# A state-space layer inside an eight-layer kernel: one 33-row product, softplus split between two engines, gates moved, the output product in three passes

## What was changed

The change rewrites M2 outside its state loop.

- **Convolution:** the multiplication by the first tap moves from DVE to ACT.
- **x product:** PE makes one product of 33 rows for each chunk and batch. DVE copies the 33 rows out by batch; a second product with a 33 x 128 matrix whose last row is one (`dt_row`) spreads delta to all partitions.
- **Softplus:** ACT takes the absolute value, with the scale and bias of the argument, and then the exponential. DVE's list is put in another order, chunk 0 running ahead of chunk 1.
- **z of the second half** is projected during the first softplus, copied by ACT to the free convolution buffers `m_in`, and gets its SiLU in place when the last decay is done.
- **First-half gate:** POOL multiplies by it, behind the state loop of the first half; before, DVE did.
- **First state of a half:** ACT scales token tiles 0 to 3 and DVE tiles 4 to 7 (before, ACT 0 to 6, DVE 7). The first turn-back stands ahead of `open_sums`.
- **Output product:** it sums into banks 4 to 7, opened with zeros, in three passes: chunks 0 and 1, then 2, then 3.

```diff
                 for c in range(CT2):
                     pe.wait_ge(s_u, c + 1)
                 for b in range(BATCH):
-                        src = u2[:, c, b * SEQ:(b + 1) * SEQ]
-                        pe.matmul(bank[2 + b], dtT[:, c, :], src, start=(c == 0), stop=(c == CT2 - 1))
-                        mm = pe.matmul(bank[b][0:2 * STATE], bcT[:, c], src, start=(c == 0), stop=(c == CT2 - 1))
-                mm.then_inc(s_ssm_mm, 1)
+                        mm = pe.matmul(bank[b][0:XROWS], xpT[:, c], u2[:, c, b * SEQ:(b + 1) * SEQ], start=(c == 0), stop=(c == CT2 - 1))
...
+                for b in range(BATCH):
+                    pe.wait_ge(s_bc, b + 1)
+                    pe.matmul(bank[2 + b], dt_row[:], bcd[:, b * SEQ:(b + 1) * SEQ], start=True, stop=True).then_inc(s_ssm_mm, 1)
...
+                for c in range(2):
+                    project(CT2 + 2 + c, 4 + 2 * c, s_z_mm)
...
                 for half in range(2):
...
                     for c in range(2):
+                        pe.wait_ge(s_sz, 2 * half + c + 1)
                         turn_input(half, c)
-                    if half:
-                        pe.wait_ge(s_y5, 2)
+                for c in range(2):
+                        turn_back(half, 0, c)
                 for c in range(4):
                         open_sums(c)
-                    for c in range(2):
-                        turn_back(half, 0, c)
...
-                    for c in range(2):
-                        project(CT2 + 2 * half + c, 4 + 2 * c, s_z_mm)
+                    if half == 0:
+                    for c in range(2):
+                            project(CT2 + c, 4 + 2 * c, s_z_mm)
...
+                for c in range(4):
+                    open_sums(4 + c)
+                pe.wait_ge(s_y5, 4)
+                out_product((0, 1), False)
+                pe.wait_ge(s_y5, 7)
+                out_product((2,), False)
                 pe.wait_ge(s_y5, 8)
-                token_major(outT, u2, 0, CT2, s_o5_mm)
+                out_product((3,), True)
```

On POOL, between the two state loops:

```diff
                 for half in range(2):
                     states(pool, half, state)
+                    if half == 0:
+                        pool.wait_ge(s_y5, 2)
+                        for c in range(2):
+                            pool.wait_ge(s_sz, 2 + c + 1)
+                            pool.tensor_tensor(u2[:, c], u2[:, c], sz2[:, c], ALU.mult).then_inc(s_y5, 1)
```

On ACT, in the convolution and at the head of a half:

```diff
                         act.copy(xi2[c % 2][:, :, TAPS - 1:], psum[:, 4 + 2 * (c % 2):6 + 2 * (c % 2), :]).then_inc(s_in, 1)
+                        act.wait_ge(s_in, 2 * c + 1)
+                        act.mul(u2[:, c].rearrange("p (b s) -> p b s", b=BATCH), xi2[c % 2][:, :, 0:SEQ], conv_w[:, c, 0:1]).then_inc(s_in, 1)
...
+                        act.activation(du2[:, c], dt_raw[:], ACT.Abs, scale=col_b("L2_attn_dt_w", m), bias=col_b("L2_attn_dt_b", m)
+                                       ).then_inc(s_sp_fn, 1)
+                        act.wait_ge(s_sp_fn, 6 * half + 2 * c + 1)
+                        act.activation(du2[:, c], du2[:, c], ACT.Exp, scale=-1.0).then_inc(s_sp_fn, 1)
...
+                    copy_input(half, 0)
+                    decay_of(half, 0, 0)
+                    copy_input(half, 1)
+                    act.wait_ge(s_bc, BATCH + 1)
                     scale_input(half, 0, 0)
-                    scale_input(half, 0, 1)
+                    decay_of(half, 0, 1)
                     scale_input(half, 1, 0)
```

More of the change, by code:

```diff
@@ L477, in build, with scaled @@
         SCALED = TT - 1
+        def scaled(half, n, b):
+            return 2 * (STATE * half + n) + b + 1 - half - (n > 0)
         s_scan = sem("m2_state_ready")
@@ L1516, in state_space2, with out_product @@
                     pe.wait_ge(s_scan, 2 * STATE * (half + 1))
-                    for c in range(2):
-                        project(CT2 + 2 * half + c, 4 + 2 * c, s_z_mm)
+                    if half == 0:
+                        for c in range(2):
+                            project(CT2 + c, 4 + 2 * c, s_z_mm)
+                def out_product(ks, last):
+                    for j in range(TT):
+                        for k in ks:
+                            mm = pe.matmul(bank[4 + j // 2][:, (j % 2) * DM:(j % 2 + 1) * DM], u2[:, k, j * P:(j + 1) * P],
+                                           outT[:, k, :], start=False, stop=True, skip_group_check=True)
+                        if last and j % 2:
+                            mm.then_inc(s_o5_mm, 1)
+                for c in range(4):
[4 more added lines that the diff above has]
+                out_product((2,), False)
                 pe.wait_ge(s_y5, 8)
-                token_major(outT, u2, 0, CT2, s_o5_mm)
+                out_product((3,), True)
             def ternary2():
@@ L1957, in scale_input @@
                     if n == 0:
-                        act.wait_ge(s_duT, DUT_0 + 4 * half + 2 + b + 1)
+                        act.wait_ge(s_duT, DUT_0 + 4 * half + 3)
+                    elif n == 1 and b == 1:
+                        act.wait_ge(s_duT, DUT_0 + 4 * half + 4)
                     elif n > 1 and b == 0:
@@ L1970, in copy_input @@
                                  bank[4 + 2 * c + b].rearrange("p (j d) -> p j d", j=ST)).then_inc(s_duT, 1)
-                def gate_z(half):
+                for half in range(2):
+                    act.wait_ge(s_sp_arg, 1)
+                    for c in range(2):
+                        m = 2 * half + c
+                        act.activation(du2[:, c], dt_raw[:], ACT.Abs, scale=col_b("L2_attn_dt_w", m), bias=col_b("L2_attn_dt_b", m)
+                                       ).then_inc(s_sp_fn, 1)
+                        act.wait_ge(s_sp_fn, 6 * half + 2 * c + 1)
+                        act.activation(du2[:, c], du2[:, c], ACT.Exp, scale=-1.0).then_inc(s_sp_fn, 1)
+                    for c in range(2):
+                        act.wait_ge(s_sp_arg, 1 + 2 * half + c + 1)
+                        if half:
+                            act.wait_ge(s_hc, 2 * STATE - 1 + c)
+                        act.activation(tmp2[1][:, c], tmp2[0][:, c], ACT.Ln).then_inc(s_sp_fn, 1)
@@ L1973, in gate_z @@
                     for c in range(2):
                         act.wait_ge(s_z_mm, 2 * half + c + 1)
[L1975 to L1982, removed]
[L1983 to L1990 removed]
+                        z = psum[:, 4 + 2 * c:6 + 2 * c, :]
@@ L1991, in state_space2 @@
+                        if half:
+                            act.activation(sz2[:, c].rearrange("p (b s) -> p b s", b=BATCH), z, ACT.Silu).then_inc(s_sz, 1)
+                        else:
+                            act.copy(xi2[c][:, :, 0:SEQ], z).then_inc(s_sz, 1)
+                    copy_input(half, 0)
+                    decay_of(half, 0, 0)
+                    copy_input(half, 1)
+                    act.wait_ge(s_bc, BATCH + 1)
                     scale_input(half, 0, 0)
-                    scale_input(half, 0, 1)
+                    decay_of(half, 0, 1)
@@ L2002, in state_space2 @@
                             scale_input(half, n + 2, 0)
-                gate_z(1)
+                for c in range(2):
+                    act.wait_ge(s_sz, c + 1)
+                    act.activation(xi2[c][:, :, 0:SEQ], xi2[c][:, :, 0:SEQ], ACT.Silu).then_inc(s_sz, 1)
             def attention3():
```

127 lines of the change are left out of this document (69 added, 58 removed).

## The program it belongs to

```
xn = x * rsqrt(mean(x * x) + EPS) * norm_w
x_inner, z = split(xn @ in_proj_w.T)             # 512 channels each
xc = silu(conv(x_inner, 4 taps) + conv_b)        # u below
x_ssm = xc @ x_proj_w.T                          # 33 columns: B (16), C (16), delta (1)
dt = softplus(x_ssm[..., -1:] * dt_w[:, 0] + dt_b)
A = -exp(A_log)
h = exp(dt * A) * h + dt * u * B                 # for each of 16 states, along 512 steps
y = sum over the states of h * C + D_param * u
out = (y * silu(z)) @ out_proj_w.T + residual
```

## Where the time went without the edit

| | us |
|---|---|
| median of 3 runs | 1772.1 (1771.44 to 1772.18) |
| time of the profiled execution | 1774.03 |
| its span, first to last instruction | 1771.7 |
| PE busy | 1577.6 (89% of the span) |
| DVE busy | 989.2 (56%) |
| ACT busy | 613.2 (35%) |
| POOL busy | 308.8 (17%) |

### One profiled run, no edit

How to read it: one execution, slowest core, us unless ns; L and a number is a source line. 1 busy time by engine, 2 the same in 40 slices (tenths; PEclk the granted TensorE clock), 3 DMA queues, 4 the chain that set the end, 5 groups by cost and what they waited for, 6 DMA issues and landing times. The chain is left out here.

```text
span 1771.7 us, 20293 instructions
## 1 busy us (share of the span) xinstructions
PE 1577.6 (89%) x7447; PEld 1049.4 (59%) x7447; DVE 989.2 (56%) x1821; ACT 613.2 (35%) x1189; POOL 308.8 (17%) x217
## 2 busy tenths in 40 slices
PE   7899999999899767989885859899888899988998
PEld 3366676668666523565774335455565555555887
DVE  4566666640422689343441779999335677745444
ACT  0033333320121221202220369799143355543222
POOL 1000000000210300103003229668373000000000
PEclk9999999999899879989997869989989999999999
DMA  5200000400421400013543012222000233101112
GB/s 167 71 19 13 12 18 12 107 23 0 132 94 58 137 0 1 1 48 117 183 141 106 12 37 102 77 70 97 16 0 6 59 100 103 31 1 37 59 59 61
DMA packets 94429, 105.73 MB, mean 60 GB/s; under 512 B 13926, under 2 KB 78042, under 8 KB 94223
## 3 DMA queue, kind: packets, MB, share of 16 engines
q1 hardware_dynamic: 91278, 96.39, 17.9%
q0 software_dynamic: 3072, 8.30, 1.5%
HBM read 83.65 MB, written 14.81 MB: 56 GB/s over the span
## 5 line engine op out<-in xcount | busy, mean ns | idle before, releaser
L949 POOL TENSOR_TENSOR m_state_c<-m_state,m_c 128x1024 f32<-128x1024 f32 x64 | 152.0, 2377 | 100.3 <-DVE m_state L2610 82.9
L2610 DVE TENSOR_TENSOR_SCAN m_state<-m_decay,psum 128x512 f32<-128x512 f32 x128 | 149.0, 1207 | 14.9 <-POOL m_state_c L949 9.6
L2721 DVE TENSOR_REDUCE a_max_pieces<-psum 128x4 f32<-128x512 f32 (+2 forms) x176 | 107.7, 639 | 53.1 <-PE psum L1609 30.5
L2019 ACT ACTIVATE a_probT<-psum 128x512 f32<-128x512 f32 (+1 forms) x176 | 97.4, 559 | 90.4 <-PE psum L1636 86.9
L1491 PE MATMUL psum<-m_state_c,ident 128*128 128x512 f32 x256 | 122.7, 602 | 2.3 <-POOL m_state_c L949 2.3
L1032 PE MATMUL psum<-ones_bf,ident_bf 128*128 128x512 bf16 x399 | 99.7, 409 | 22.1 <-DVE var_eps L2105 4.9
L897 POOL TENSOR_TENSOR rstd<-var_eps,half_neg 128x4 f32<-128x4 f32 x18 | 20.2, 1121 | 440.4 <-DVE var_eps L2105 440.2
L1962 ACT ACTIVATE m_b_inputT<-m_dtuT,m_bcT 128x256 f32<-128x256 f32 x224 | 95.3, 496 | 2.4 <-PE psum L1483 2.2
L2325 DVE TENSOR_TENSOR f_h<-f_silu,psum 128x512 f32<-128x512 f32 (+1 forms) x46 | 31.5, 686 | 100.4 <-ACT f_silu L1799 99.7
L1606 PE MATMUL psum<-a_k_stack,a_q_stack 96*128 96x512 f32 (+1 forms) x176 | 82.5, 473 | 4.8 <-DMA a_k_stack<-a_k_low 4.3
L1032 PEld LDWEIGHTS psum<-ones_bf,ident_bf 128*128 128x128 bf16 x399 | 40.5, 104 | 76.9 <-issue 13.1
(11 more groups left out here) (402 smaller groups left out, 3294.3 us busy)
## 6 DMA issues: line engine op xcount, KB each, us to landing
f_fc<-in_L_ffn_fc_w_dram SPq DMA_DIRECT2D x16, 1024.0 KB, 7.8
m_c<-m_c_rows SPq DMA_DIRECT2D x32, 512.0 KB, 3.6
f_share<-f_share_rows SPq DMA_DIRECT2D x32, 256.0 KB, 3.2
f_out_rows<-f_out SPq DMA_DIRECT2D x16, 256.0 KB, 2.3
f_slot_rows<-f_out SPq DMA_DIRECT2D x1, 2560.0 KB, 9.6
f_rows_in<-f_slot_rows SPq DMA_DIRECT2D x10, 256.0 KB, 3.1
wq<-in_L_attn_Wq_dram SPq DMA_DIRECT2D x16, 128.0 KB, 2.1
wkv<-in_L_attn_Wk_dram SPq DMA_DIRECT2D x16, 128.0 KB, 2.2
```

The source lines that it names most:

```text
L949: pool.tensor_tensor(hc2[c][:], h2[c][:], c_wide[v][:].rearrange("p (b s) -> p b s", b=BATCH), ALU.mult).then_inc(s_hc, 1)
L2019: act.activation(probT3[n % 2][:, PROB3[i]:PROB3[i] + wide], bank[TURNED3[at % 3]][:, 0:wide], ACT.Exp).then_inc(s_exp3, 1)
L2610: ins = dve.tensor_tensor_scan(h2[c][:, b], dec2[c][:, b], bank[4 + 2 * c + b], 0.0, ALU.mult, ALU.add)
L2721: dve.tensor_reduce(max_of3[n % 2][:, int(diagonal), t_, heads[0]:heads[-1] + 1], o, AX.X, ALU.max).then_inc(s_max3, 1)
```

## On the chip

Faster: a run takes 0.74% less time than it did.

The changed kernel takes 1757.2 us (median of five runs, 1754.43 to 1762.51) against 1771.4; the ratio is 0.9926 (95% interval 0.9907 to 0.9945), 14.2 us less. The forecast was 1758.0, range 1753 to 1763. Run again beside the last experiments it had a ratio of 0.9919 (0.9904 to 0.9934). Its profiled execution took 1759.76 us, with a span of 1756.9.

A forecast was written before the change was run, and what follows sets the result against it. M2 outside its state loop was taken as bound by no one engine, with four places setting the end. First half 5.8, gap 0 and tail 8.3 sum to 14.1 us, taking the median from 1772.1 to 1758.0; range 1753 to 1763.

The forecast's parts named there:

- First half: From the convolution to the first scan: first scan at 1043.4 instead of 1049.27, 5.8 us gained.
- x product's end: End of the x product near 1019.1 instead of 1024.15 us, a gain of 5.0.
- from delta complete to the second product with u: First softplus: 1021.55 to 1036.5, from 3.5 us on ACT and 11.4 on DVE; 15.6 before.
- from there to the first scan: Turning, copies, scalings and turning back ahead of the first scan: 6.9 us against 7.14 before.
- the pass for the absolute value: ACT's added pass in the softplus, priced as the exponential at 1.1 us.
- the convolution: Convolution with DVE still setting the pace: last SiLU done at 1017.15 instead of 1018.65, 1.5 us sooner.
- x product: Eight products of 1.02 us instead of sixteen, so PE catches up before the last chunk: 5.0 us gained.
- The rival of the falling clock: PE idles between x product chunks and runs partly at half clock; delta 2.2 us later, 11.9 gained, 1760.2; chance 0.24.
- Gap: Between the halves' scans: gain 0 (0.5 to -0.4), as POOL's gates hold up DVE's scalings.
- the rival without the hold: Between the halves, POOL's gates do not hold DVE's scalings: 3.9 us more, 18.0 gained, 1754.1; chance 0.17.
- Tail: After the last state: z's move and output product in passes gain 8.6 us by rows, taken as 8.3.
- the 0.3 taken off for what had no row: Tail: 8.6 lowered to 8.3 because opening the banks and the pass order have no row of their own.

The follow-up runs named there:

- the last experiments: Changed kernel plus late POOL gates, early exponential table load and PE kept busy in the first softplus (ratio 0.9882), then also before the second half's turning back (0.9881).
- PE filled: Changed kernel with first tap on DVE, plus nine unused matmuls behind the second and third x product chunks: first scan 47.26 us, ratio 0.9932.
- both experiments: Changed kernel with the first half's gates back on DVE (gap 22.50 us, ratio 0.9908), or on POOL behind DVE's scalings (gap 20.99, ratio 0.9896).
- the late gates: Changed kernel with POOL's first-half gates waiting until DVE's four second-half scalings are done: gap 20.99 us instead of 24.51, ratio 0.9896.
- the second set: Changed kernel run again unaltered, beside the combined edits: ratio 0.9919 to the kernel before (0.9904 to 0.9934).

## Review

### Why the prediction was right, point by point

**First half**, predicted 5.8, measured 5.91 (51.44 less 45.53). Its steps: x product's end, predicted 5.0 sooner, was 5.3; from delta complete to the second product with u, predicted 15.0 us long, took 14.9 (1020.51 to 1035.43), where it was 15.6; from there to the first scan, predicted 6.9, took 6.92. So 5.3 of the 5.9 lie at the end of the x product. No run takes back the absolute value on ACT, DVE's new order or the halved scaling, so what each of these brings is not shown. Two prices were off and small: the pass for the absolute value, taken as an exponential at 1.1, took 1.24. The Trainium skill ("ScalarE: Activation LUTs", "What ACT_TABLE_LOAD costs") adds a fixed time for each column operand of such a pass; by its figures a pass with scale and bias columns on 1024 elements is an estimated 1.23, which the trace's 1.24 bears out. And the convolution was 1.7, not 1.5.

**x product**: the mechanism (PE bound before, following the convolution now) is shown, but the prediction put all 5.0 us on eight products instead of sixteen; of the 5.3 measured, 2.3 are the price of one.

**The rival of the falling clock** (0.24) did not come: the granted clock is 1.00 up to 1028 us:

```profile
1017.90:1028.00 10.10, 9.55 (x28) 4.02 (x28) 7.68 (x10) 7.37 (x7) 0.00 (x0) 1.00 0.34 112
```

It was close. With 0.8 to 1.0 us more between chunks (the first tap back on DVE) it came and put the first scan 2.9 us later, near the 2.2 that the rival counts for delta. The rival takes this through to the end; in the sum of M2 nothing of it was left (261.61 against 261.55 with PE filled), so that a falling clock there costs time is not shown.

**Gap**, predicted 0, measured 0.12: right, and for the reason named. One scaling slipped in between the two gates, as assumed: of the four, two took 2.20 and 2.43 us (each held to the end of a gate), two 0.34. The rule of the Trainium skill ("SBUF — State Buffer", "Who interferes with whom") that spoke against the move holds here in both experiments; the rival without the hold (0.17, 3.9 us) is refuted, and its price was near the 3.5 that the late gates gained.

**Tail**, predicted 8.3, measured 8.35. The prediction counted the gates as covered by the first pass (0.9 against 9.24 us up to the product's start), and that held. It did not say that without the passes the product would run partly at half clock; that would have made the covered wait worth 4.45 rather than 2.8. That the size fits to 0.05 is in part luck: the sum by rows was 8.6, because it priced the output product at 13.7 us in the new kernel and at 14.08 in the old, where both took 14.08; the 0.3 taken off for what had no row happened to make up for it.

**What the sum left out.** The states were 0.5 us shorter in all (84.57 and 84.83 against 84.63 and 84.28). M2's sum is 14.87 us, the span's difference 14.8: M2 began 1.0 us sooner for reasons ahead of it, and the blocks behind gave back 1.1. Neither was traced; both are inside what one execution differs from the next.

### What to carry to other kernels

When an engine is relieved, ask what it will do in the time that it gains: here PE's shorter work left gaps, and whether its clock outlived them decided between 1.7 and 4.6 us up to the first scan for one multiplication on another engine. Follow such a gain to the end of the block before counting it: the states behind gave the difference back. Work moved to an idle engine costs what it blocks: two gates on POOL were free by the engine's own list and cost 3.5 us on DVE's until they stood 1.6 us later. Edits that meet at one wait are worth more together than the sum of their parts taken singly, so price them as a pair.

### What the runs showed of the hardware that was not expected

- PE took 0.87 us for each 128 x 33 product on 512 columns when sixteen of them followed each other, and 1.01 when products with 128 and 32 weight columns alternated, with medians of 592 to 604 ns for an instruction in both. The width alone is not it: z's products, with 128 columns throughout, take 0.44 us per instruction (7.03 for sixteen), two to a product. What the alternation does was not tried.
- A wait of PE of 2.80 us ahead of the output product was followed by 3.4 us at a granted clock of 0.52; gaps of 1.55 and 1.93 in the convolution left it at 1.00, gaps of 2.51 and 2.72 did not. The gap's length alone doesn't decide: in the kernel with the tap on DVE and PE filled, a wait of 2.78 us ahead of the first turn left the clock at 1.00 (eight tiles in 1.06).
- The sixteen states of a half take 83.3 to 85.8 us, with the same instructions in every kernel from the second state on. Against the changed kernel an edit ahead of the loop lost up to 1.2 or gained up to 1.4 us there. In the five shortest (83.27 to 83.86) the second state's turning back, 16 tiles, ran at full clock throughout (1.09 us for eight), and no scaling by DVE took over 0.63 us. In the 23 others part of that turning back ran slower (1.55 to 1.97 for the second eight), and in 22 of them one scaling or two, 0.33 alone, took 1.2 to 2.3 us, to some 0.15 behind the end of a POOL product that had started ahead of it: the hold of the gates again, inside the loop. In the changed kernel:

```profile
1051.35 2.37 POOL L954 TENSOR_TENSOR m_state_c<-m_state,m_c 128x1024 f32<-128x1024 f32 x1 [1.86 <-PE psum L1504]
...
1052.24 1.63 DVE L2637 TENSOR_SCALAR m_b_inputT<-m_dtuT,m_bcT 128x256 f32<-128x256 f32 x1
```

  The longest, 85.8, has no held scaling; there POOL waited 2.97 us. This is read from the traces; no run was made for it.
- The changed kernel's runs spread over 8.4 us (1751.3 to 1759.8 in the second set), more than what most single edits here bring.
